# Lag attention folded about the middle of the sequence, with a new order of its stages

**Profile.** One profiled execution on the slowest core, in us unless ns is written; L12 is line 12 of the kernel. 1 busy time (PEld: TensorE's weight loads), 2 busy tenths in 40 slices (PEclk: granted clock), 3 DMA queues, 4 the chain that ended last, 5 costly groups with the idle time before them and its releaser, 6 DMA issues. The chain is left out here.

```text
span 1539.5 us, 19881 instructions
## 1 busy us (share of the span) xinstructions
PE 1344.9 (87%) x6035; PEld 889.6 (58%) x6041; DVE 824.2 (54%) x2222; ACT 512.3 (33%) x824; POOL 431.1 (28%) x486
## 2 busy tenths in 40 slices
PE   5999999999997589989999999269999999947886
PEld 2454454445444485435777777158888888724443
DVE  4778877877875346001333333365444443238996
ACT  2332322223231240002444444322122222138884
POOL 1223222322321100621122222462111110037885
PEclk9999999999999778989999999679999999969999
DMA  5210120400200260311786876426322321120112
GB/s 184 82 56 28 59 77 27 163 27 14 96 1 1 85 246 1 108 28 56 241 256 217 264 243 199 176 92 169 110 91 91 104 82 55 55 62 28 54 54 82
DMA packets 53522, 156.52 MB, mean 102 GB/s; under 512 B 7136, under 2 KB 17376, under 8 KB 53344
## 3 DMA queue, kind: packets, MB, share of 16 engines
q1 hardware_dynamic: 39184, 113.91, 20.9%
q0 software_dynamic: 14288, 41.97, 9.8%
HBM read 113.35 MB, written 45.66 MB: 103 GB/s over the span
## 5 line engine op out<-in xcount | busy, mean ns | idle before, releaser
L44 PE MATMUL xa_bank<-xa_xT_hi,M_hi 128*128 128x256 f32 x512 | 153.4, 300 | 0.0
L52 PE MATMUL la_bank<-la_v_raw,la_tab 128*128 128x512 f32 x256 | 119.4, 610 | 29.1 <-ACT la_v_spec L285 16.3
L46 PE MATMUL xa_bank<-xa_xT_hi,M_lo 128*128 128x256 f32 x512 | 143.9, 281 | 0.0
L45 PE MATMUL xa_bank<-xa_xT_lo,M_hi 128*128 128x256 f32 x512 | 143.8, 281 | 0.0
L1053 PEld LDWEIGHTS ex_bank<-ex_gu,ex_xT 128*128 128x128 f32 x624 | 117.9, 192 | 21.5 <-issue 20.3
L52 PE MATMUL la_bank<-la_osum,la_tab 128*128 128x512 f32 x256 | 116.6, 610 | 13.8 <-POOL la_osum L246 13.8
L1053 PE MATMUL ex_bank<-ex_gu,ex_xT 128*128 128x224 f32 x624 | 126.2, 356 | 0.7 <-ACT ex_xT L978 0.7
L246 POOL TENSOR_TENSOR la_osum<-la_oprod 128x512 f32<-128x512 f32 x64 | 82.7, 1312 | 152.7 <-DVE la_oprod L405 152.7
L52 PE MATMUL la_bank<-la_wT,la_tab 128*128 128x512 f32 x256 | 112.6, 593 | 1.2 <-ACT la_wT L306 1.2
L52 PEld LDWEIGHTS la_bank<-la_v_raw,la_tab 128*128 128x128 f32 x256 | 48.4, 194 | 96.2 <-issue 56.3
L1246 ACT ACTIVATE xa_A<-xa_bank,shift 128x256 f32<-128x256 f32 x64 | 30.3, 473 | 208.9 <-PE xa_bank L46 208.9
(11 more groups left out here) (264 smaller groups left out, 2697.6 us busy)
## 6 DMA issues: line engine op xcount, KB each, us to landing
produced<-Wq SPq DMA_DIRECT2D x39, 512.0 KB
ex_gu<-in_gate_up SPq DMA_DIRECT2D x16, 896.0 KB, 6.7
X<-in_x SPq DMA_DIRECT2D x8, 1024.0 KB, 7.0
la_v_raw<-in_ctx SPq DMA_DIRECT2D x16, 512.0 KB, 4.4
produced<-la_zeros SPq DMA_DIRECT2D x16, 512.0 KB, 5.2
normal<-rt_xn SPq DMA_DIRECT2D x16, 512.0 KB, 3.4
xa_fT<-in_ctx_T SPq DMA_DIRECT2D x8, 1024.0 KB, 5.5
xa_f<-in_ctx SPq DMA_DIRECT2D x8, 1024.0 KB, 5.1
```

The lines of the kernel that those rows point to most:

```text
L44: pe.matmul(out, a[0], b[0], start=first, stop=False)
L45: pe.matmul(out, a[0], b[1], start=False, stop=False)
L46: return pe.matmul(out, a[1], b[0], start=False, stop=last)
L52: return pe.matmul(out, a, b, start=first, stop=last)
```

**Timings so far.**

| | before |
|---|---|
| time, median of 3 runs | 1540.58 us (1538.12 to 1543.05) |
| profiled execution, its time / its span | 1541.2 / 1539.5 us |
| TensorE busy | 1344.9 us (87%) |
| VectorE busy | 824.2 us (54%) |
| ScalarE / GpSimd busy | 512.3 / 431.1 us |
| mean granted TensorE clock | 0.95 |

**Task.**

```python
qf = jnp.fft.fft(q, axis=2); kf = jnp.fft.fft(k, axis=2)
corr = jnp.fft.ifft(qf * jnp.conj(kf), axis=2).real
topk = int(C * np.log(L))                      # 11 of 256 lags
w, idx = jax.lax.top_k(corr.transpose(0, 1, 3, 2), topk)
w = jax.nn.softmax(w, axis=-1)
for i in range(topk):
    g = jnp.minimum(idx[:, :, None, :, i] + pos, L - 1)
    out = out + w[:, :, None, :, i] * jnp.take_along_axis(v, g, axis=2)
...
x = x + jnp.tanh(g_xattn[0]) * _L0_xattn_ref(_layernorm(x, axis=-1), ctx_4096, ctx_4096)
x = x + jnp.tanh(g_ffn[0]) * _L0_ffn_ref(_layernorm(x, axis=-1), L0_ffn_gate_w, L0_ffn_u, L0_ffn_g, L0_ffn_d)
x = x + jnp.tanh(g_xattn[1]) * _L1_xattn_ref(_layernorm(x, axis=-1), ctx_4096, L1_xattn_Wq, L1_xattn_bq, L1_xattn_Wk, L1_xattn_bk)
x = x + jnp.tanh(g_ffn[1]) * _L1_ffn_ref(_layernorm(x, axis=-1), L1_ffn_w_gate, L1_ffn_s_wgate, L1_ffn_w_up, L1_ffn_s_wup, L1_ffn_w_down, L1_ffn_s_wdown, L1_ffn_inv_gate, L1_ffn_inv_up, L1_ffn_inv_inter)
```

**Patch.** Rows 128 to 255 of every batch are stored in reverse order, so that row p and its mirror lie on one partition; sums and differences of the two halves ("folds", made on GpSimd) replace one of two products with the tables. The clamp and the middle lag get products with small tables of their own (`last_t`, `sign_t`). The spectra of a unit take 8 products of 128x512 in place of 12, those of the weights 6 in place of 8; `positions` keeps 8 but is done in two parts, and `correlate` moves between them. On VectorE the output products and the correlation products both stand between the third and fourth search, a copy becomes a memset, and the scaling of the weights goes to ScalarE. The layer-norm tables go from VectorE to GpSimd, in all stages that use them. The spectra of the context have three buffers in place of two, the tables are loaded in two parts, and one step is added at the end of the pipeline. Blank lines and smaller parts of the diff are left out.

```diff
+def mirrored(x):
+    return np.concatenate([x[:, :P], x[:, P:][:, ::-1]], 1)
...
-        vs = sb("v_spec", [P, 2, 5, C])
+        vs = sb("v_spec", [P, 3, 5, C])
...
-            sp.dma_start(tab[:], tables).then_inc(s["tab_in"], 16)
+            sp.dma_start(tab[:, 0:LAGS_AT], tables[:, 0:LAGS_AT]).then_inc(s["tab_in"], 16)
             sp.dma_start(graw[:], column(gate, 0)).then_inc(s["gate_in"], 16)
             load_v(1, 0, 1)
+            sp.dma_start(tab[:, LAGS_AT:], tables[:, LAGS_AT:]).then_inc(s["tab_rest"], 16)
...
+            def v_halves(u, b, h):
+                pool.wait_ge(v_in[h], 16 * (b + 1))
+                pool.tensor_tensor(v_less[:, h, :], v_raw[:, h, 0, :], v_raw[:, h, 1, :], ALU.subtract).then_inc(s["v_fold"], 1)
+                pool.tensor_tensor(v_raw[:, h, 0, :], v_raw[:, h, 0, :], v_raw[:, h, 1, :], ALU.add).then_inc(s["v_fold"], 1)
+            def q_halves(u):
+                pool.wait_ge(s["q_ready"], 2 * u + 2)
+                pool.tensor_tensor(q_less[:], q_n[:, 0, :], q_n[:, 1, :], ALU.subtract).then_inc(s["q_fold"], 1)
+                pool.tensor_tensor(q_n[:, 0, :], q_n[:, 0, :], q_n[:, 1, :], ALU.add).then_inc(s["q_fold"], 1)
+            def w_halves(u, g):
+                pool.wait_ge(s["wdone"], 4 * u + 2 * g + 2)
+                two = slice(2 * g, 2 * g + 2)
+                a, b = wt[:, two, 1:P], wt[:, two, P + 1:L]
+                pool.tensor_tensor(w_less[:, two, 1:P], a, b, ALU.subtract).then_inc(s["w_fold"], 1)
+                pool.tensor_copy(w_less[:, two, 0:1], wt[:, two, P:P + 1]).then_inc(s["w_fold"], 1)
+                pool.tensor_tensor(a, a, b, ALU.add).then_inc(s["w_fold"], 1)
...
-                before, after = on(-1), on(1)
+                before2, before, now, after, next2 = on(-2), on(-1), on(0), on(1), on(2)
                 if before:
                     for i in range(4):
                         o_sum(before[0], i)
                 if after:
                     c_sums(after[0])
-                if before and before[2] == 1:
-                    scales_after.on_pool(pool, before[1])
+                if now:
+                    w_halves(now[0], 0)
+                    w_halves(now[0], 1)
+                if next2:
+                    v_halves(*next2)
+                    q_halves(next2[0])
+                if before2 and before2[2] == 1:
+                    scales_after.on_pool(pool, before2[1])
...
-                at_least(act, s["wdone2"], 4 * u)
+                at_least(act, s["wdone2"], 4 * (u - 1) + 2 * g + 2)
...
+            def share(u, c):
+                act.wait_ge(s["wrec"], 4 * u + c + 1)
+                act.activation(wt[:, c, :], wt[:, c, :], ACT.Identity, scale=wrec[:, c:c + 1]).then_inc(s["wdone"], 1)
...
-                before, now, after, next2 = on(-1), on(0), on(1), on(2)
+                now, after, next2 = on(0), on(1), on(2)
                 if now:
-                    lags_out(now[0], 0)
-                    lags_out(now[0], 1)
                     exponent(now[0], 0)
                     exponent(now[0], 1)
+                    share(now[0], 0)
+                    exponent(now[0], 2)
+                    share(now[0], 1)
                 if after:
-                    spectra(after[0], after[2], False)
-                if now:
-                    exponent(now[0], 2)
-                    exponent(now[0], 3)
-                if after:
-                    spectra(after[0], after[2], True)
+                    spectra(after[0], False)
                 if next2:
                     for j in range(2):
                         normalise(*next2, j)
+                if after:
+                    spectra(after[0], True)
+                if now:
+                    share(now[0], 2)
+                    exponent(now[0], 3)
+                    share(now[0], 3)
+                if after:
+                    lags_out(after[0], 0)
+                    lags_out(after[0], 1)
...
+                    else:
+                        dve.reciprocal(wrec[:, c:c + 1], wsum[:, c:c + 1]).then_inc(s["wrec"], 1)
                 for c in range(4):
-                    if c == 2:
+                    if c == 1:
+                        earlier()
+                    at_least(dve, s["corr_sb"], 2 * u + c // 2 + 1)
+                    finish(c - 1, 0)
+                    if c == 3:
                         between()
-                    at_least(dve, s["corr_sb"], 2 * u + c // 2 + 1)
-                    count("top_chain", finish(c - 1, 0))
                     count("top_chain", dve.max(top[:, c, 0:8], corr[:, c, :]))
                     reached("top_chain")
                     dve.tensor_scalar(neg_max[:, c:c + 1], top[:, c, 0:1], -1.0, None, ALU.mult).then_inc(s["maxed"], 1)
                     count("top_chain", dve.match_replace(rest[:], top[:, c, 0:8], corr[:, c, :], LOWEST))
                     reached("top_chain")
-                    count("top_chain", finish(c - 1, 1))
+                    finish(c - 1, 1)
                     count("top_chain", dve.max(top[:, c, 8:16], rest[:]))
                     reached("top_chain")
-                    count("top_chain", dve.tensor_copy(nextv[:, 0:TOPK - 8], top[:, c, 8:TOPK]))
+                    count("top_chain", dve.memset(top[:, c, TOPK:16], LOWEST))
                     reached("top_chain")
-                    count("wdone", finish(c - 1, 2))
-                    count("wdone2", dve.match_replace(rest[:], nextv[:], rest[:], LOWEST))
+                    dve.memset(spare[:], 0.0)
+                    count("wdone2", dve.match_replace(rest[:], top[:, c, 8:16], rest[:], LOWEST))
                     reached("wdone2")
-                count("top_chain", finish(3, 0))
+                finish(3, 0)
                 reached("top_chain")
-                count("top_chain", finish(3, 1))
-                reached("top_chain")
-                count("wdone", finish(3, 2))
+                finish(3, 1)
...
+            def add(u, b, h, j):
+                at_least(dve, s["out_pe"], 2 * u + j + 1)
+                xs = X[:, bass.ds(2 * b + j, 1), halfsl(h)]
+                dve.scalar_tensor_tensor(out=xs, in0=bank[4 + j][:].rearrange("p (a c) -> p a c", a=1), scalar=tg[:, 0:1], in1=xs,
+                                         op0=ALU.mult, op1=ALU.add).then_inc(s[f"added{j}"], 1)
...
-                before, now, after = on(-1), on(0), on(1)
-                def output_spectra():
+                before2, before, now, after = on(-2), on(-1), on(0), on(1)
+                def last_rows():
+                    if before2:
+                        add(*before2, 1)
+                def products():
                     if before:
                         o_products(before[0], before[2])
+                    if after:
+                        c_products(after[0], after[2])
                 if now:
-                    lags(now[0], output_spectra)
+                    lags(now[0], last_rows, products)
                 else:
-                    output_spectra()
-                if after:
-                    c_products(after[0], after[2])
+                    last_rows()
+                    products()
                 if before:
-                    add(*before)
-                    if before[2] == 1:
-                        at_least(dve, s["added"], before[0] + 1)
-                        scales_after.variance(dve, X, before[1])
-                        scales_after.tables(dve, before[1])
+                    add(*before, 0)
+                if before2 and before2[2] == 1:
+                    at_least(dve, s["added0"], before2[0] + 1)
+                    at_least(dve, s["added1"], before2[0] + 1)
+                    scales_after.variance(dve, X, before2[1])
                 if due is not None:
                     dve.wait_ge(x_in, 16 * (due + 1))
                     norm.variance(dve, X, due)
-                    norm.tables(dve, due)
...
             def spectra(u, b, h):
-                pe.wait_ge(v_in[h], 16 * (b + 1))
+                more, less, last = v_raw[:, h, 0, :], v_less[:, h, :], v_raw[:, h, 1, :]
+                at_least(pe, s["v_fold"], 2 * u + 2)
                 at_least(pe, s["corr_sb"], 2 * u)
-                for i in range(2):
-                    for j in range(2):
-                        m = full_product(pe, bank[2 + i][:], ext_t(j, i), v_raw[:, h, j, :], j == 0, j == 1)
-                m.then_inc(s["spec_v1"], 1)
-                at_least(pe, s["q_ready"], 2 * u + 2)
+                full_product(pe, bank[2][:], rows_t(0), more, True, False)
+                full_product(pe, bank[2][:], last_t(0), last, False, True)
+                full_product(pe, bank[3][:], rows_t(1), less).then_inc(s["spec_v1"], 1)
+                at_least(pe, s["q_fold"], 2 * u + 2)
                 at_least(pe, s["prods"], 4 * u)
-                for i in range(2):
-                    for j in range(2):
```

(181 more changed lines are left out.)

52 lines of the change are left out of this document (15 added, 37 removed).

**Estimate beforehand.** TensorE was taken as lag attention's limit, VectorE nearly a second: 29.94 us a unit less 5.1, taken as 25.2 with catching, so 4.7 less over 15 to 16 units, 70 to 75 us. Forecast 1468 us, 8 in 10 between 1448 and 1495.

**Outcome.** The edit saved 4.4% of the run time.

The change takes 1471.49 us (median of four runs, 1470.26 to 1474.65) against 1539.35 us before on the same chip: a ratio of 0.9557, 95% interval 0.9538 to 0.9577, or about 68 us less. The forecast was 1468 us.

The account below looks back on a forecast made before the run.

Parts of the forecast that it names:

- TensorE is the limit, and six products save 5.1 us a unit: Lag attention: TensorE, busy 114.76 of 120 us, bounds the unit; six products fewer take 29.94 us to 24.8 us.
- The wait of 1.2 us for the first context spectra stays: TensorE's main wait in a unit, for ScalarE's last copy of the first context spectra, was expected to stay at 1.2 us.
- a serial chain through ScalarE and GpSimd: Rival: weight path and folds ahead of the spectra chain over 30 us into every unit; kernel 1556 us; chance of slower 0.04.
- the 19 us forecast: GpSimd's load a unit in lag attention: 8.4 us before plus folds and tables, some 19 us, off the path.
- The new order lets VectorE go on, and the two engines catch on each other a little: 25.2 us: Correlation ahead of the transposes frees VectorE for its next search; TensorE and VectorE, nearly equally loaded, give 25.2 us a unit.
- the 0.4 us that were added for the catching: Allowance in each lag attention unit for TensorE and VectorE delaying each other: 25.2 us taken where 24.8 us were left.
- Start, end and other layers unchanged: Everything outside the middle of lag attention was taken as unchanged in time.
- the 70 to 75 us forecast for 15 to 16 units: Gain over the lag attention stage: 4.7 us less a unit over 15 to 16 units, 70 to 75 us.
- 2.9 us less work on VectorE: VectorE, 23.8 us a unit in lag attention, loses 1.4 us of scalings and an estimated 1.5 us of small table work.

**Why the prediction was right, and where it was not.**

The main cause of the 68 us: in the middle of lag attention a unit (one batch and half of the columns; there are 16) takes 24.68 us in place of 29.95. TensorE is full before and after, and it has six products of 128x512 fewer in each unit, 5.1 of the 5.3 us. Its list without waits takes 28.36 us with the six products, measured in the changed kernel with six products done twice, and 23.2 us without them; its waits are 1.6 us before and 1.5 us after. The removal pays only because other parts of the change keep these waits short. With the removal alone a unit took 30.77 us, and with the whole change but the wait that the third buffer for the context spectra allows, 30.70 us. With the removal and the third buffer and nothing else it took 29.5 us, with the whole change but its order 25.79 us; the 3.7 us between these two belong to the work moved off VectorE (scaling of the weights, layer-norm tables), the folds, smaller changes of waits and the clock behind them, which were not taken apart. These worths do not add up to 5.3 us, as each was measured with other parts in place.

- **TensorE is the limit, and six products save 5.1 us a unit.** The size was right, the limit was not. In the kernel before, TensorE's own list is 1.6 us shorter than the unit, and what sets the unit is a closed loop: output products, copies of the next context spectra into the buffers just freed, second context spectra, positions, VectorE's addition and layer-norm work, two searches. Its rows, from the kernel before:

```profile
181.49 2.52 DVE L405 TENSOR_TENSOR la_oprod<-la_bank,la_v_spec 128x512 f32<-128x512 f32 x4 [0.19 <-POOL la_osum L246]
184.04 0.60 ACT L281 ACTIVATE la_v_spec<-la_bank 128x512 f32<-128x512 f32 x1 [6.62 <-DVE la_oprod L405]
189.74 7.03 PE L52 MATMUL la_bank<-la_osum,la_tab 128*128 128x512 f32 x16
196.94 1.41 DVE L412 SCALAR_TENSOR_TENSOR X<-la_bank,la_tg,X 128x512 f32 x2 [3.73 <-PE la_bank L52]
203.64 0.43 DVE L369 MAX8 la_top<-la_corr 128x8 f32<-128x256 f32 x1
208.88 2.48 DVE L405 TENSOR_TENSOR la_oprod<-la_bank,la_v_spec 128x512 f32<-128x512 f32 x4
```

  Each step starts as the one before ends, and the next output products end 30 us after the last (184.01 us, then 208.88 + 5.1). Only one of the six products lies in it. With six products left out of the kernel before and nothing else changed, a unit took 30.77 us, not 24.8, and the kernel 1556.5 us: the removal alone brings nothing. The prediction took TensorE, busy 114.76 of 120 us, for the limit, which a fuller look at who waits for whom would have doubted: ScalarE's 6.62 us for the output products and VectorE's 3.73 us for the positions are two links of the loop.
- **The wait of 1.2 us for the first context spectra stays.** It measured 0.84 us, but that was luck as far as the reason given goes, that the same copies precede. TensorE makes only q products meanwhile, and these fall from four to two, from 3.4 to 1.7 us; with copies as late as before the wait would have grown by that much. It stayed because the copies start earlier, 0.5 us after the start of the q products (185.65 against 185.19 us) where they started 2.6 us after it (184.04 against 181.42 us), and the prediction did not name what allows that, the third buffer. With the changed kernel made to wait as with two buffers, TensorE waited 4.80 us, the clock fell, and the kernel took 1556.85 us. This was the strongest way to a slower result, and the prediction named another (a serial chain through ScalarE and GpSimd), which did not bind: TensorE's only large wait in the change is the 0.84 us for the copies. GpSimd was busy 18.36 us a unit, near the 19 us forecast.
- **The new order lets VectorE go on, and the two engines catch on each other a little: 25.2 us.** Measured 24.68, so the 0.4 us that were added for the catching did not come. With the old order put back (and the copies of the turned weights kept ahead) the unit took 25.79 us and the kernel 1487.72 us, so the order is worth 1.1 us a unit, in which TensorE waits 1.26 us for GpSimd's correlation sums; the waits left in the change come to 1.5 us.
- **Start, end and other layers unchanged.** Off by small terms of both signs. In the traces the start lost 0.7 us, the 14 units from the second to the sixteenth gained 69.0 us, the end of the stage 6.0 us, and 3.4 us were given back behind it; the stage itself gained 74.3 us, inside the 70 to 75 us forecast for 15 to 16 units. At each of two exits the layer-norm tables, now on GpSimd, end 3.3 us after VectorE's statistics where they ended 2.0 us after them. The rows of the change at the end of lag attention:

```profile
447.09 0.15 DVE L665 BATCH_NORM_AGGREGATE running_ln_mv<-running_ln_stats 128x2 f32<-128x12 f32 x1
447.32 0.20 POOL L637 TENSOR_TENSOR running_ln_small<-running_ln_mv,running_ln_small 128x2 f32<-128x2 f32 x1 [12.63 <-DVE running_ln_mv L665]
447.60 2.07 POOL L637 TENSOR_TENSOR running_ln_small<-running_ln_small 128x2 f32<-128x2 f32 x6
450.32 0.20 POOL L649 TENSOR_TENSOR running_ln_shift<-running_ln_small 128x2 f32<-128x2 f32 x1
```

  Where the other 0.8 us of the 3.4 are lost was not traced; the moves of the tables and of the weights' scaling off VectorE were not tried alone, so their share in the gain, at most part of the 3.7 us a unit named above, stays open. The prediction counted 2.9 us less work on VectorE; it was busy 20.92 us a unit in place of 23.8, so that size came out.

The sum came out (1471 for 1468 us) because the change has all its parts together. That is partly luck: the same sum, 5.1 us a unit less, would have been made for the removal alone, which was slower than the kernel before.

**What to carry to other kernels.**

An engine that is busy 96% of the time need not be the limit: before a removal is priced, follow a few long waits of the other engines round until they close, and add up that loop; here it was 1.6 us longer than the full engine's own list. The reduction of work paid here only with the buffer that let the next stage start earlier and with relief of the engine that shares the loop: the wait of one buffer fewer cost 6.0 us a unit, more than the 5.1 us of work saved. Work put back into the finished kernel prices it too low where it fills waits: six products of 5.1 us cost 3.7 us. When an order is undone as an experiment, look in the trace for a wait that the edit itself made: here it was two thirds of the difference.

**What the runs showed of the hardware.**

TensorE's clock made a wait dearer than its length. After 4.80 us without work, the next 4.5 us were granted 0.50, the lower level of 1.2 GHz, though TensorE was busy 4.44 of them; after 5.70 us without work, the granted clock was 0.60 over the next 4 us. After a wait of 2.62 us (six products left out, three buffers) the granted clock was 0.73 from 262.0 to 268.4 us, and the next three products took 4.3 us where the same three take 2.7 us later in the unit. The waits of 0.83 to 1.66 us in the kernels with the whole change or with the old order put back left it at 1.00 in the middle of the stage. So 4.0 us more of waiting made a unit 6.0 us longer. The Trainium skill ("TensorE: Matmul & The Clock Gate", part 1, on the HAM clock gate) says that the array's clock goes to 1.2 GHz when TensorE has idled. The trace agrees, with 0.50 of 2.4 GHz behind the wait of 4.80 us.
